# A graph layer with mixture of experts: row blocks of 128 in uneven groups instead of 112 in even ones

**Trace summary.** The page is one execution under the profiler, slowest core; times in us unless marked ns, Lnnn a source line. Parts: engine busy times, 40 slices in busy tenths (PEclk is TensorE's granted clock), DMA queues, the critical chain, the costliest instruction groups (busy, mean ns, idle before and its releaser), DMA issues.

```text
span 820.2 us, 13781 instructions
## 1 busy us (share of the span) xinstructions
PE 749.8 (91%) x4434; PEld 680.7 (83%) x4434; DVE 522.9 (64%) x1148; ACT 439.9 (54%) x748; POOL 494.9 (60%) x492
## 2 busy tenths in 40 slices
PE   1668998967899999999999999999999999998995
PEld 1545776656789999999999999999999999987995
DVE  6889975767567665656565565567565666555443
ACT  2975332316756556555655566545655565555552
POOL 4106777776457777777677777777777777300000
PEclk9956999988899999999999999999999999999998
DMA  9827666739423435333433353333533334100000
GB/s 229 337 83 238 184 185 186 215 108 363 160 78 96 117 103 173 110 106 106 149 118 107 109 162 110 110 111 99 171 108 106 107 115 125 46 1 23 2 1 22
DMA packets 53565, 104.12 MB, mean 127 GB/s; under 512 B 13818, under 2 KB 36826, under 8 KB 53335
## 3 DMA queue, kind: packets, MB, share of 16 engines
q0 software_dynamic: 22624, 61.96, 26.0%
q1 hardware_dynamic: 29895, 36.20, 14.2%
q10 hardware_dynamic: 1008, 5.51, 1.8%
HBM read 87.55 MB, written 19.29 MB: 130 GB/s over the span
## 4 chain that ended last, share of the span: by engine, by line
PE 64%; POOL 16%; issue 7%; DVE 6%; DMA 4%; ACT 2%; SPq 1%; ACTq 0%; DVEq 0%; POOLq 0%
POOL G L468 15%; PE bank L1440 10%; PE bank L1601 6%; PE bank L1602 5%; PE bank L1603 5%; PE bank L1583 5%; PE bank L1584 5%; PE bank L1569 5%; PE bank L1589 5%; PE bank L1570 5%; PE bank L1571 5%; DMA p_rowv<-row_in 1%; PE bank L1482 1%; PE bank L1465 1%; PE bank L1483 1%
## 5 line engine op out<-in xcount | busy, mean ns | idle before, releaser
L468 POOL DMA_INDIRECT G<-table_d,win x448 | 471.7, 1053 | 161.9 <-issue 139.0
L678 ACT ACTIVATE t<-bank,bnbi,bnsc 128x448 f32<-128x448 f32 x224 | 156.0, 723 | 140.8 <-PE bank L1589 73.2
L1176 DVE TENSOR_TENSOR h<-t,h 128x896 fp32r<-128x896 f32 x112 | 122.0, 1094 | 164.0 <-ACT h L688 163.4
L688 ACT ACTIVATE h<-t 128x896 fp32r<-128x896 f32 x112 | 105.7, 950 | 69.0 <-PE bank L1603 68.8
L1601 PE MATMUL bank<-whi,h 128*112 128x256 f32 x448 | 127.6, 285 | 3.8 <-DVE acc L1268 3.8
L1602 PE MATMUL bank<-wlo,h 128*112 128x256 f32 x448 | 126.4, 282 | 0.0
L1603 PE MATMUL bank<-whi,h 128*112 128x256 f32 x448 | 126.2, 282 | 0.0
L1440 PE MATMUL bank<-G,oh 128*112 128x512 f16 x448 | 115.9, 403 | 9.0 <-DMA G<-table_d,win 9.0
L1440 PEld LDWEIGHTS bank<-G,oh 128*112 128x112 f16 x448 | 100.7, 283 | 11.9 <-DMA G<-table_d,win 8.4
L1569 PE MATMUL bank<-x2T,whi 128*128 128x448 f32 x224 | 89.1, 398 | 0.9 <-DVE x2T L1192 0.9
L1268 DVE SCALAR_TENSOR_TENSOR acc<-bank,wn,acc 112x256 f32<-112x256 f32 x196 | 81.1, 475 | 3.1 <-PE bank L1603 3.1
(11 more groups left out here) (240 smaller groups left out, 1264.9 us busy)
## 6 DMA issues: line engine op xcount, KB each, us to landing
G<-table_d,win POOLq DMA_INDIRECT x448
xnT_d<-xT SPq DMA_DIRECT2D x28, 224.0 KB, 2.8
xg<-xnT_d SPq DMA_DIRECT2D x7, 896.0 KB, 5.7
wraw<-wffn_in ACTq DMA_DIRECT2D x7, 768.0 KB, 9.1
x_all<-x_in SPq DMA_DIRECT2D x4, 784.0 KB, 12.9
self_d<-xn SPq DMA_DIRECT2D x4, 784.0 KB, 7.8
xc_d<-x_in SPq DMA_DIRECT2D x1, 3136.0 KB, 19.2
bs<-xc_d SPq DMA_DIRECT2D x28, 112.0 KB, 2.1
```

The source lines that it names most:

```text
L468: pool.indirect_dma_start(G[:, u, s, :], None, table_d, bass.IndirectOffsetOnAxis(ap=win[:, t, u * US + s, 0:1], axis=0),).then_inc(S[f"ga ...
L678: act.activation(buf[:, c, :], banks[c][:, 0:GN], ACT.Relu, bias=bnbi[:, l, e, c:c + 1], scale=bnsc[:, l, e, c:c + 1]).then_inc(S[name + " ...
```

**Timings so far.**

- time, median of 3 (lowest to highest): 821.12 us (820.98 to 823.43)
- the profiled execution's time, its span: 821.91 us, 820.2 us
- TensorE busy (matmul): 749.8 us, 91% of the span
- VectorE, ScalarE, GpSimd busy: 522.9, 439.9, 494.9 us
- TensorE busy, 0 to 60, 60 to 120, 120 to 180: 28.81, 55.83, 49.62 us
- TensorE busy, 400 to 500 us: 99.55 us, granted clock 1.00
- TensorE's waits for gathers at L1440: 9.0 us in 5 waits, the longest 3.5 us
- gathers: 448, mean 1053 ns, 471.7 us busy

**Computes.**

```python
xn = layernorm(x)                                   # x: 3125 x 256, float32
# graph convolution over 53125 edges sorted by dst, W: 256 x 256
h = xn @ W.T
out = segment_sum(h[src] * (dinv[src] * dinv[dst])[:, None], dst) + b
gnn = a * xn + (1 - a) * out
# linear attention, 8 heads of 32, then an mlp
q, k, v = split(xn @ w_qkv + b_qkv); k = ln(k); v = ln(v)
ret = q @ (k.T @ v / N) + xn
mix = gelu(ret @ w1 + b1) @ w2 + b2 + xn
x = x + gnn + mix
# 8 dense experts of three 256 x 256 layers, weighted by a softmax router
x2 = layernorm(x)
h = relu(bn(x2 @ W1[e] + b1[e])); h = relu(bn(h @ W2[e] + b2[e])); y_e = h @ Wo[e] + bo[e]
x = x + sum_e y_e * w[:, e]
```

**Patch.** Tiles are of 128 rows, 25 of them, in groups of 4, 4, 4, 4, 3, 3 and 3; the last tile does 64 rows in the experts. A window holds 2304 edges, so a unit is nine gathers. In the prologue six units, not eight, are added up inside the loop of turns; the two of tile 3 follow behind it, the second of them after the mlp's first products, and those of tile 4 before the transposes of the normalized rows and after the routing. The buffer of the mlp's input shares memory with that of its output, and the aggregate's separate buffer is dropped. The groups from 3 on are written out instead of looped. Core of the diff:

```diff
-P = 112
-NT = 28
+P = 128
+NT = 25
 NP = P * NT
 TG = 4
-NG = NT // TG
+SIZES = (4, 4, 4, 4, 3, 3, 3)
+NG = len(SIZES)
+TAIL = 64
-WIN = 2048
-UNIT_TURNS = {8: (0, 0), 11: (0, 1), 14: (1, 0), 17: (1, 1), 19: (2, 0), 22: (2, 1), 25: (3, 0), 28: (3, 1)}
+WIN = 2304
+UNIT_TURNS = {8: (0, 0), 12: (0, 1), 15: (1, 0), 19: (1, 1), 22: (2, 0), 25: (2, 1)}
-US = 8
+US = WS // 2
-        xg = sb("xg", [128, TG, 2, 2, P], f32r)
+        gT = sb("gT", [128, 2, 2, GN], f32r)
+        xg = gT[...].rearrange("p (t h c n) -> p t h c n", t=TG, h=2, c=2)
-        ag1 = sb("ag1", [P, D], f32)
...
+        def cols(q):
+            return (tiles(q) - 1) * P + TAIL if final(q) else tiles(q) * P
...
             def layer1(g, e):
-                        pe.matmul(H1P[c][:, 0:GN], hi_of(e)[:, 0, k, w], x2T[:, 0, k, :], ...)
+                        pe.matmul(H1P[c][:, 0:n], hi_of(e)[:, 0, k, w], x2T[:, 0, k, 0:n], ...)
...
             def layer3(g, e):
-                for t in range(TG):
+                for t in range(tiles(g)):
...
-            agg(TG, 0)
             agg_transpose(0, 0)
+            agg(TG - 1, 0)
...
             mlp(0)
             project_agg(2)
+            agg(TG - 1, 1)
+            for t in range(3):
+                project_mlp(t)
             agg_transpose(0, 3)
-            agg(TG, 1)
             project_agg(3)
-            for t in range(TG):
-                project_mlp(t)
+            project_mlp(3)
+            agg(TG, 0)
             for t in range(TG):
                 x2_transpose(0, t)
             layer1(0, 0)
             route(0)
+            agg(TG, 1)
...
-            with pe.Fori(0, NG - 2) as g:
+            with pe.Fori(0, 3) as g:
                 group(g, True, True)
-            group(NG - 2, True, False)
-            group(NG - 1, False, False)
+            for g in range(3, NG):
+                group(g, g < NG - 1, g < NG - 2)
```

More of the change, by code:

```diff
@@ L212, in base_of @@
                 return bs0[:, t - 2, i, :]
-            return bs[:, t % 2, i, :]
+            return bs[:, (first(q) + t) % 2 if isinstance(q, int) else t % 2, i, :]
         B = [ctx.enter_context(nc.psum_tensor(f"bank{i}", [128, 512], f32)) for i in range(8)]
@@ L287, in alone, with final, tiles, first @@
             return isinstance(q, int) and q == 0
+        def final(q):
+            return isinstance(q, int) and q == NG - 1
+        def tiles(q):
+            return SIZES[q] if isinstance(q, int) else TG
+        def first(q):
+            return sum(SIZES[:q]) if isinstance(q, int) else q * TG
+        def cols(q):
+            return (tiles(q) - 1) * P + TAIL if final(q) else tiles(q) * P
+        def rows_of(q, t):
+            return TAIL if final(q) and t == tiles(q) - 1 else P
+        def x_at(q, t):
+            return tiles(q) - 1 + t
+        def w_at(q):
+            return 2 * tiles(q) - int(final(q))
+        def y_base(g, e):
+            return first(g) * EXP + e * tiles(g)
         def mt_of(q, t):
@@ L295, in mt_count, with mp_count @@
         def mt_count(q, at):
-            return q * 9 + (1 + at)
+            return first(q) * 2 + q + (1 + at)
         def a0_count(q):
-            return 0 if alone(q) else q * 9 - 1
+            return 0 if alone(q) else first(q) * 2 + q - 1
+        def mp_count(q, n):
+            return first(q) * 2 + n
         @block.sync
@@ L357, in load_xg @@
             def load_xg(q):
+                n = tiles(q)
                 settle(sp)
-                sp.dma_start(xg[:, :, :, :, :].rearrange("p t h c n -> p t (h c n)").bitcast(f32),
-                             xnT_d[ds(q * TG, TG), :, :].rearrange("t p n -> p t n")).then_inc(S["xg_in"], 16)
+                sp.dma_start(xg[:, 0:n, :, :, :].rearrange("p t h c n -> p t (h c n)").bitcast(f32),
+                             xnT_d[ds(first(q), n), :, :].rearrange("t p n -> p t n")).then_inc(S["xg_in"], 16)
             def load_first(t):
@@ L385, in _, with next_base @@
             sp.sem_inc(S["out_sent"], 1)
[L387 to L396, removed]
+            def next_base(tile):
+                sp.wait_ge(S["bs_used"], tile - (3 if tile < TG + 2 else 1))
+                load_base(tile, tile % 2)
@@ L397, in _ @@
+            for tile in (TG, TG + 1):
+                next_base(tile)
+            sp.wait_ge(S["mp_ps"], TG)
             for k in range(XT):
-                sp.wait_ge(S[f"xT_out{k}"], 16 * (NT // XT))
+                sp.wait_ge(S[f"xT_out{k}"], 16 * ((NT + XT - 1 - k) // XT))
             load_xg(1)
[L400 to L417, removed]
+            ov = out_d.rearrange("(t p) d -> p t d", p=P)
+            for g in range(NG):
+                q = g + 1
+                last_tile = first(q) + tiles(q) - 1 if q < NG else 0
+                for tile in range(first(q) + 2, min(last_tile + 2, NT)):
+                    next_base(tile)
+                if q + 1 < NG:
+                    sp.wait_ge(S["mp_ps"], mp_count(q, tiles(q)))
+                    load_xg(q + 1)
+                if 0 < last_tile < NT - 2:
+                    next_base(last_tile + 2)
+                sp.wait_ge(S["y_used"], y_base(g, EXP))
+                full = tiles(g) - int(final(g))
+                sp.dma_start(ov[:, first(g):first(g) + full, :], acc[:, 0:full, :]).then_inc(S["out_sent"], 16)
@@ L420, in _ @@
+            sp.dma_start(out_d[(NT - 1) * P:(NT - 1) * P + TAIL, :], acc[0:TAIL, full, :]).then_inc(S["out_sent"], 16)
+            after(sp, "out_sent", NG * 16 + 16)
         @block.gpsimd
@@ L478, in tile_gathers @@
                     gather_unit(t, u)
[L480 removed]
+            for n_pair in range(NPAIR):
+                m = min(2, NT - 2 * n_pair)
                 pool.wait_ge(S["tb_ready"], n_pair + 1)
[L482 to L484 removed]
+                pool.dma_start(table_d[n_pair * (2 * P):n_pair * (2 * P) + m * P, :].rearrange("(m p) d -> p m d", p=P),
+                               pair_buf(n_pair)[:, 0:m, :, :].rearrange("p m h d -> p m (h d)")).then_inc(S["tb_out"], 16)
+            pool.wait_ge(S["tb_out"], 16 * NPAIR)
             for t in range(2):
@@ L525, in normalize @@
                 act.wait_ge(S["ln_ready"], i + 1)
-                with act.Fori(7 * i, 7 * i + 7) as t:
+                with act.Fori(BLK[i], BLK[i + 1]) as t:
                     act.activation(xn[:, ds(t, 1), :], x_all[:, ds(t, 1), :], ACT.Identity,
@@ L533, in row_sums @@
                 act.wait_ge(S[f"x_in{i}"], 16)
-                for t in range(7 * i, 7 * i + 7):
-                    after(act, "ln_sum", t - 14)
+                for t in range(BLK[i], BLK[i + 1]):
+                    after(act, "ln_sum", t - BLK[2])
                     act.activation(T["sq"][:, 0:D], x_all[:, t, :], ACT.Copy, accum_out=T["sums"][:, t, 0:1])\
@@ L541, in row_squares @@
                 act.wait_ge(S["ln_mean"], i - 1)
-                for t in range(7 * i, 7 * i + 7):
-                    act.wait_ge(S["ln_square"], t - 14) if t > 14 else act.wait_ge(S["ln_sum"], 14)
+                for t in range(BLK[i], BLK[i + 1]):
+                    act.wait_ge(S["ln_square"], t - BLK[2]) if t > BLK[2] else act.wait_ge(S["ln_sum"], NT - BLK[2])
                     act.activation(T["sq"][:, 0:D], x_all[:, t, :], ACT.Square, bias=T["nmean"][:, t:t + 1],
@@ L593, in table_high @@
                 buf = pair_buf(n)
-                for m in range(2):
+                for m in range(min(2, NT - 2 * n)):
                     t = n * 2 + m
@@ L599, in _ @@
             act.wait_ge(S["dinv_sb"], 1)
-            for pair in range(NT // 2):
+            for pair in range(NPAIR):
                 table_high(pair)
@@ L635, in agg_high @@
                 else:
-                    after(act, "mp_ps", q * 8 + t if t else q * 8 - 4)
+                    after(act, "mp_ps", first(q) * 2 + t if t else mp_count(q, -tiles(q - 1)))
                 act.wait_ge(S["mt_ps"], (mt_count(q, A_AT[t]) if t else a0_count(q)) + 1)
@@ L751, in group @@
                 q = g + 1
+                n = tiles(q) if prepare else 0
                 if prepare:
@@ L813, in row_stats @@
             def row_stats(i):
+                first, n = BLK[i], BLK[i + 1] - BLK[i]
                 dve.wait_ge(S[f"x_in{i}"], 16)
-                after(dve, "ln_var", 7 * i)
-                for t in range(7):
-                    ins = dve.bn_stats(T["bst"][:, t, :], x_all[:, 7 * i + t, :])
+                after(dve, "ln_var", first)
+                for t in range(n):
+                    ins = dve.bn_stats(T["bst"][:, t, :], x_all[:, first + t, :])
                 link(ins)
-                for t in range(7):
-                    dve.bn_aggr(T["mv"][:, 7 * i + t, :], T["bst"][:, t, :]).then_inc(S["ln_var"], 1)
+                for t in range(n):
+                    dve.bn_aggr(T["mv"][:, first + t, :], T["bst"][:, t, :]).then_inc(S["ln_var"], 1)
             def row_scales(i):
-                w = slice(7 * i, 7 * i + 7)
+                w = slice(BLK[i], BLK[i + 1])
```

(128 more changed lines are left out.)

226 lines of the change are left out of this document (119 added, 107 removed).

**Outcome.** The edit saved 3.1% of the run time.

The new kernel takes 796.09 us (795.22 to 797.37), against 821.05 us for the one before beside it: ratio 0.969, 95% interval 0.9667 to 0.9714. The profiled execution took 795.22 us, its span is 793.5 us.

What follows compares the result with a forecast made beforehand. Past the first 200 us TensorE was taken to set the time, its matmuls costing by moving columns. From 821 us, 23 less on TensorE, 6 less in the prologue and 4 more for gathers gave 796 us, range 785 to 810.

Steps and rivals of the forecast that it cites:

- The main term of the sum: On TensorE: what goes by tile falls with 28 to 25 tiles, about 23 us less, 17 us of it in layer 3.
- The other 6 us of the 23: On TensorE: projections lose 36 matmuls, 4 us; transposes, bias and routing lose about 2 us.
- the prologue's 6 us: Prologue: key/value loop three turns shorter at about 3.2 us each, same 72 gathers end the wait, later part overlaps better; 6 us less.
- The 4 us laid on the gathers: Groups: nine gathers take 11.3 us a unit, with ten to twelve us between units, so TensorE is held up 4 us more.
- The strongest way to slower: Four-tile groups: each of 24 units prepared inside waits one gather more, 1.26 us, so 30 us, ending at 826 us; slower 0.06.

**Why the prediction was right.**

The forecast was 796 us, and 796.09 us were measured. The main term of the sum held; the one for the prologue did not, and a last group shorter than its columns give, which the forecast didn't have, made up for most of it. That the total came so close is in part luck.

The main cause is the number of row blocks. TensorE sets the time of the groups, and its matmuls cost by moving columns: 0.12 us for 256, 0.21 for 448, 0.23 for 512. The forecast said that layers 1 and 2 keep their 3136 columns while all that goes by tile falls from 28 to 25, 23 us less on TensorE, 17 of them in layer 3. With the 144 layer-3 matmuls put back alone, the new kernel took 810.71 us, 14.6 us of those 17; part of the price doesn't show in the second of the groups of three tiles, where TensorE had idle time. With 112 rows and all else of the new program the kernel took 833.16 us, so no other part of the change brings the gain by itself. The other 6 us of the 23, for projections, transposes, bias and routing, weren't tried alone. By stage: a group with 512 columns that prepares four tiles was to cost 192 matmuls x 64 columns x 0.46 ns = 5.7 us more and 8 one-hot matmuls of 0.21 us, and 7.2 us were measured (95.7 for 88.5) with five of a unit's gathers only. The three groups of three tiles got 15.8, 14.9 and 21.8 us shorter.

The step that failed is the prologue's 6 us. It was to come from a shorter key/value loop and better overlap behind it. The loop did get shorter, from 94.6 to 81.2 us between its first tile's sums and its last's, about 3.5 us a turn before where the forecast had 3.2, and so did the prologue, by 12.1 us to the first group, but group 0 took 116.5 us for 96.7 and gave that back: both together are 7.7 us longer, about what group 0's wider columns and ninth one-hot matmuls cost anyway, so the net gain is about nothing. The gathers go out one every 1.26 us at best, and in the new kernel their stream lies on the chain without a break from 71.5 to 281.8 us. It starts 4.8 us earlier, and it has no pause that another order of the prologue could fill. With four of nine gathers left out, group 0 fell to 105.5 us. But leaving gathers out doesn't bring the 6 us back: with five of a unit's gathers in both kernels, prologue and group 0 together took 291.3 us for 280.9 before. So the trace shows what paced these two stages, and that the gathers alone took the prologue's gain is not shown.

The 4 us laid on the gathers were of the right order. With most of them left out the kernel before took 809.58 us, 13 us less, and the new one 775.37 us, 21 us less; by the profiled spans it is 15.3 and 18.6. So the gathers became dearer by 3 to 8 us, and the runs don't tell it closer; the spans put the extra behind group 0, where leaving gathers out brought 5.1 us after and nothing before. TensorE's own waits for them rose from 9.0 to 19.1 us. The strongest way to slower was of this kind, a gather more of waiting at each of 24 units, 30 us. It came in part: the two groups after group 0 took 98.5 and 96.5 us, where 95.7 us each were measured with most gathers left out. That is 3.6 us for 16 units and not 1.26 a unit. A group's 72 gathers, with the longer ones among them and the 0.30 us between two, took 98.3 and 96.5 us there, beside 95.7 us of work on TensorE: the two streams are nearly as long, and only the difference is waited for.

What stands in the place of most of the prologue's 6 us is the last group, of 320 columns on three tiles where it had 448 on four. It fell by 21.8 us, from 81.3 to 59.5, where columns give about 17: 192 matmuls of layers 1 and 2 with 128 columns less, 192 x 128 x 0.46 ns = 11.3 us, and 48 of layer 3, 5.7 us. Part of the other 4.8 lies at the very end. From the last expert's layer 1 on, before and then after:

```profile
793.80:820.20 26.40, 17.97 (x110) 16.69 (x108) 11.16 (x21) 7.83 (x10) 0.00 (x0) 0.90 0.06 18
```

```profile
774.24:793.50 19.26, 12.27 (x92) 11.57 (x90) 8.53 (x17) 6.33 (x10) 0.00 (x0) 0.99 0.06 18
```

It is 7.1 us shorter. Columns explain 4.2 of them: 36 matmuls of layers 1 and 2 with 128 columns less, 36 x 128 x 0.46 ns = 2.1 us, and 18 of layer 3 left out, 18 x 0.118 = 2.1 us. TensorE idled 8.4 us before and 7.0 after, and its granted clock was 0.90 there and is 0.99. In the whole last group TensorE's idle time fell from 11.9 to 9.3 us and its granted clock rose from 0.97 to 1.00, so about half of the 4.8 us is idle time and the other half is busy time that columns don't explain and the clock may. With the last tile at full 128 rows the group took 7.5 us more, for 5.7 by columns, which points the same way; what is the chain through ScalarE and VectorE, and what the clock, wasn't tried alone.

**What to carry to other kernels.**

Where TensorE sets the time and a matmul costs by its moving columns, fill the stationary side to 128: fewer row blocks take out whole matmuls, while work that moves the rows themselves stays as it was. Before crediting a shorter stage, ask which stream runs through it into the next; here the prologue ended 12.1 us earlier, and the next group, paced by a gather stream without pauses, still ended 7.7 us later than before. An order of units made for one unit size need not suit another: with tiles of 112 rows and eight gathers in place of nine the same order lost 11 us.

**What the runs showed of the hardware.**

The one-hot weights (float16) load in 141 ns on the mean with 128 columns, and took 283 ns with 112. The page's groups before, and then after:

```profile
L1440 PEld LDWEIGHTS bank<-G,oh 128*112 128x112 f16 x448 | 100.7, 283 | 11.9 <-DMA G<-table_d,win 8.4
L1601 PEld LDWEIGHTS bank<-whi,h 128*112 128x112 f32 x448 | 78.9, 176 | 4.6 <-issue 4.3
```

```profile
L1495 PEld LDWEIGHTS bank<-G,oh 128*128 128x128 f16 x450 | 59.8, 141 | 56.5 <-issue 22.6
...
L1658 PEld LDWEIGHTS bank<-whi,h 128*128 128x128 f32 (+1 forms) x400 | 75.4, 188 | 4.4 <-issue 3.9
```

The float32 weights of layer 3 went the other way, from 176 to 188 ns. The Trainium skill, page "TensorE: Matmul & The Clock Gate", section "Weight-path perf modes — Fast Weight Load (FWL) and DoubleRow", says that a faster load is used when the number of weights is 128 and the type is not FP32. The trace agrees on both counts, but the step between the columns of the one-hot changed with it, from 8 to 9 elements, and no run separates the two. It moved no time that could be seen: a unit's eight one-hot matmuls took 1.83 us before and its nine take about 2.0.
